# Layer 2's edges: the column numbers of two comparisons are read from a PSUM bank

### What is the reference?

```python
xt = (x @ g).reshape(n, K, -1)                       # K = 4
for k in range(K):
    msg = gw[:, k, None] * xt[src, k]
    agg = agg + jax.ops.segment_sum(msg, dst, num_segments=n)
agg = agg / deg[:, None]
```

### What was edited?

The numbers 0 to 127 (`k.iota`) and 0 to 159 (`k.steps`) are copied once, ahead of the first comparison, from SBUF into a PSUM bank of their own, and DVE's two comparisons read them there. The other operand (`drel`, `rel`) and the outputs stay in SBUF. Counts, order and waits of the comparisons are as before.

```diff
         drel_t = ps("g_drel_t", [P, 512])[0:z.NT, 0:P]
+        near = ps("g_near_dve", [P, 512])
+        numbers, steps = near[:, 0:W], near[:, W:W + WS]
...
-                        v.tensor_tensor(hot[u][:, :, :], k.iota[:, :].unsqueeze(1).to_broadcast([P, SUB, W]),
+                        v.tensor_tensor(hot[u][:, :, :], numbers.unsqueeze(1).to_broadcast([P, SUB, W]),
...
                 def expand():
-                    v.tensor_tensor(onehot[:, :, :], k.steps[:, :].unsqueeze(1).to_broadcast([P, SC, WS]),
+                    v.tensor_tensor(onehot[:, :, :], steps.unsqueeze(1).to_broadcast([P, SC, WS]),
...
                 count = n_windows(dve, k)
+                v.tensor_copy(numbers, k.iota[:, :])
+                v.tensor_copy(steps, k.steps[:, :])
+                dve.drain()
                 hots(0, 0, 0)
```

### Where does the old version spend its time?

One profiled execution on the slowest core, in us unless ns is written; L12 is line 12 of the kernel. 1 busy time (PEld: TensorE's weight loads), 2 busy tenths in 40 slices (PEclk: granted clock), 3 DMA queues, 4 the chain that ended last, 5 costly groups with the idle time before them and its releaser, 6 DMA issues. The chain is left out here.

```text
span 8641.9 us, 137472 instructions
## 1 busy us (share of the span) xinstructions
PE 5074.4 (59%) x48309; PEld 4266.3 (49%) x48310; DVE 5252.2 (61%) x9068; ACT 1647.2 (19%) x3235; POOL 4280.5 (50%) x4139
## 2 busy tenths in 40 slices
PE   2545444445454522233665535999985777777777
PEld 1333333333333322222555524999984666666665
DVE  5666666666666643444555556666664777777773
ACT  0111111111111100002111311000002333333333
POOL 3556655555566555440556533555431555555550
PEclk7767776677777766665667757999985999999885
DMA  3222222222222154451000311111112333333330
GB/s 100 83 87 87 73 86 82 87 72 87 82 87 79 50 102 97 95 84 54 25 23 23 92 37 24 26 25 26 24 18 65 95 96 98 102 96 95 95 98 8
DMA packets 385046, 597.44 MB, mean 69 GB/s; under 512 B 154736, under 2 KB 314532, under 8 KB 369636
## 3 DMA queue, kind: packets, MB, share of 16 engines
q1 hardware_dynamic: 241258, 470.49, 18.1%
q0 software_dynamic: 132896, 116.77, 6.5%
q10 hardware_dynamic: 10454, 4.04, 0.2%
HBM read 517.19 MB, written 211.55 MB: 84 GB/s over the span
## 5 line engine op out<-in xcount | busy, mean ns | idle before, releaser
L316 POOL DMA_INDIRECT pay_d<-row,place x1632 | 1695.6, 1039 | 1300.0 <-DVEq L517 748.3
L410 PE MATMUL win<-onehot,val 128*128 128x128 f32 x4998 | 798.0, 319 | 278.1 <-DVEq L517 240.8
L1767 PE MATMUL g_win<-g_hot,y_part 128*128 128x128 bf16 x14994 | 872.0, 220 | 133.5 <-DVE g_hot L1816 100.6
L2171 POOL DMA_INDIRECT m_from_src<-from_src_d,m_row x459 | 492.9, 1074 | 886.2 <-PE m_pre L2207 388.0
L1767 PEld LDWEIGHTS g_win<-g_hot,y_part 128*128 128x128 bf16 x14994 | 855.2, 98 | 149.0 <-DVE g_hot L1816 100.8
L410 PEld LDWEIGHTS win<-onehot,val 128*128 128x128 f32 x4998 | 715.1, 225 | 420.9 <-DVEq L517 295.3
L1747 POOL DMA_INDIRECT g_x<-xg_d,g_row x459 | 582.8, 1270 | 634.4 <-PE g_win L1767 429.4
L385 PE MATMUL pair<-hot_hi,hot_lo 128*128 128x392 bf16 (+3 forms) x1632 | 317.1, 365 | 867.4 <-DVE hot_hi L449 789.8
L510 DVE TENSOR_TENSOR onehot<-near_dve,drel 128x896 f32<-128x896 f32 x357 | 389.3, 1091 | 677.2 <-PE deg L414 533.3
L385 PEld LDWEIGHTS pair<-hot_hi,hot_lo 128*128 128x128 bf16 x1632 | 208.7, 134 | 1009.1 <-issue 491.1
L719 POOL DMA_INDIRECT r_x<-in_x,r_row x459 | 436.9, 952 | 435.2 <-PEq L759 246.6
(11 more groups left out here) (418 smaller groups left out, 11293.8 us busy)
## 6 DMA issues: line engine op xcount, KB each, us to landing
m_hot_t<-drow_d SPq DMA_DIRECT2D x52, 1568.0 KB
scan_d<-in_none SPq DMA_DIRECT2D x51, 1034.2 KB
lo_row<-lo_d SPq DMA_DIRECT2D x51, 1024.0 KB
m_grid<-pay_d SPq DMA_DIRECT2D x52, 882.0 KB
pay_d<-in_fill SPq DMA_DIRECT2D x51, 882.0 KB
grid<-pay_d SPq DMA_DIRECT2D x51, 882.0 KB
pay_d<-in_fill SPq DMA_DIRECT2D x51, 648.0 KB
row<-in_pay SPq DMA_DIRECT2D x51, 576.0 KB
```

Of the source, the lines that this page charges most:

```text
L316: pool.indirect_dma_start(a["pay_d"][:, :], bass.IndirectOffsetOnAxis(ap=place[j][:, c:c + 1], axis=0), row[j][:, c, :], None).then_inc(ro ...
L410: mm(win[:, :], val[u % 2][:, s, :], onehot[u % 2][:, s, :], start=(u == 0 and s == 0), stop=(u == NS - 1 and s == SUB - 1))
L1767: last = mm(win[:, h, 0:W], k.y[q][:, t, h * P:(h + 1) * P], hot[u][:, s, :], start=(t == 0 and q == 0), stop=(t == NT - 1 and q == 2))
L2171: pool.indirect_dma_start(ps_x[j][:, c, :], None, a["from_src_d"][:, :], bass.IndirectOffsetOnAxis(ap=row[j][:, c, AT_SRC:AT_SRC + 1].bitc ...
```

### How fast was the old version?

| | |
|---|---|
| median of 3 executions | 8581.65 us (8566.6 to 8618.8) |
| profiled execution, its own time | 8643.47 us |
| its span | 8641.9 us |
| mean granted TensorE clock | 0.759 |
| TensorE matmuls, whole program | 5074.4 us (59% of the span) |
| DVE | 5252.2 us (61%) |
| POOL | 4280.5 us (50%) |
| first to last `g_hot` comparison (layer 2's edges) | 5282.0 to 6430.4 us |

### What was predicted before the run?

The prediction took TensorE to bound layer 2's edges. Two copies (some 0.5 us) against at most 9.3 us of gather wait summed to between -10 and +1 us, giving 8578 us, range 8545 to 8612 us.

### Faster or slower?

The kernel now needs 1.8% more time.

The changed kernel takes 8755.82 us (median of 10 executions, 8664.79 to 8804.69), the kernel before 8586.01 us beside it (10 executions, 8550.31 to 8618.8): ratio 1.0178, 95% interval 1.0142 to 1.0214. The change makes the kernel slower, by some 153 us (0.0178 x 8586). The profiled execution took 8761.83 us, its span 8760.2 us.

A forecast was written before the change was run, and what follows sets the result against it.

The forecast's parts named there:

- TensorE is the bound of layer 2's edges: Layer 2's edges: in 280 us TensorE's matmuls are busy 274.27 us, DVE 188.62 us, POOL 146.77 us; both wait for TensorE.
- DVE gains nothing from the operand's place: Layer 2's comparisons: 1087 ns here, 1083 ns in layer 3 reading PSUM; 364 save about 1.5 us of slack.
- The two copies ahead of the stretch: Ahead of layer 2's first comparison: two copies on the path, some 0.5 us.
- POOL may gain about 150 us: Layer 2's gathers: if all 459 sank from the 1270 ns mean to the minimum, about 150 us of POOL's time.
- TensorE's 294 matmuls a block set the pace whatever POOL does: Layer 2's edges: TensorE's matmuls fix each block's time, so faster gathers bring at most 9.3 us.
- one wait of 9.3 us: Start of layer 2's stretch: the only wait for a gather, so at most 9.3 us to gain.
- The other side: Layer 2's edges: comparisons' traffic or faster gathers hold TensorE up; 1.7 us a block gives about 8670 us; chance 0.03.

### Why was the prediction wrong?

The prediction was 8578 us, between 8545 and 8612 us, and 94% sure of a time within 1% of before. The change made the kernel slower, 1.0178 times (1.0142 to 1.0214). **The main cause: with one operand in PSUM, DVE no longer slowed POOL's gathers, the gathers came in runs of one every 1.25 us, and such runs held TensorE, the bound of the stretch, up by 150 us: 129 us in gaps between its matmuls and 22 us at the lower granted clock.** With one gather let go for each used buffer for the first seven of a block's nine, all comparisons still on PSUM, and the last three of the nine moved under the f32 window matmuls, the ratio was 1.0001 (0.9962 to 1.004).

- *TensorE is the bound of layer 2's edges.* Right. That is why 150 us of its time came through whole: the stretch of these edges grew from 1148.4 to 1298.4 us.
- *DVE gains nothing from the operand's place.* Right: 1087 ns for a comparison before and after. The two copies ahead of the stretch, which the prediction put at some 0.5 us, took 295 and 317 ns, overlapping.
- *POOL may gain about 150 us.* Right: its gathers fell from 1270 to 963 ns, 141 us in 459. With the copies kept but the operands back in SBUF they took 1270 ns again, so it is the second SBUF operand that slowed them. A gather reads its row numbers from SBUF (`g_row`). The Trainium skill, "SBUF — State Buffer", section "Who interferes with whom", says that a DVE instruction with two SBUF inputs contends with a GpSimd instruction that reads SBUF, and one with at most one such input, outside some modes, does not; by that rule the gathers get faster here, and the trace agrees, 1270 against 963 ns.
- *TensorE's 294 matmuls a block set the pace whatever POOL does.* This is the step that failed. The prediction counted what waits for a gather (one wait of 9.3 us) and took POOL's pace for harmless otherwise. But in the changed kernel gathers cost TensorE time though it waits for none of them by a semaphore. From the third gather of a run at 1.25 us on, matmuls came in groups of four or five; gaps of 0.35 to 1.6 us between their starts sum to 162 us, 21 before, and the clock spent 44 us more at 1.2 GHz. In the profile this stands as "issue", with no releaser: 125.0 us against 31.9 us in TensorE's row.
- *The other side.* The prediction named it, "the faster gathers hold TensorE up", and gave it the right threshold, 1.7 us a block for 1%, but a chance of 3%. It came to 3 us a block. The kernel before had the sign already, in its first blocks, where the gathers follow each other closely:

```profile
5301.54 1.04 POOL L1747 DMA_INDIRECT g_x<-xg_d,g_row  x1 [0.30 <-issue]
5302.89 1.42 POOL L1747 DMA_INDIRECT g_x<-xg_d,g_row  x1 [0.30 <-issue]
...
5303.71 0.27 PE L1767 MATMUL g_win<-g_hot,y_part 128*128 128x128 bf16 x1 [1.05 <-issue]
5304.61 1.04 POOL L1747 DMA_INDIRECT g_x<-xg_d,g_row  x1 [0.30 <-issue]
5305.09 0.27 PE L1767 MATMUL g_win<-g_hot,y_part 128*128 128x128 bf16 x1 [1.12 <-issue]
```

Single matmuls, more than a microsecond of "issue" between them, gathers 1.3 to 1.7 us apart. The prediction does not use these lines. They show that gathers in a run can come with a TensorE that breaks up; they give no clean price, as the granted clock was at 1.2 GHz there too (from 5297.7 to 5311.3 us).

That DVE's reads of PSUM were the cause is ruled out twice: with them and paced gathers there was no loss, and without them, with nine gathers let go at once, the kernel of before lost 3.25% (ratio 1.0325, 1.0297 to 1.0354) in the same pattern. The bytes are ruled out as well: with 16 bytes a row in place of 272, and as many rows, the ratio was 1.0155 (1.0115 to 1.0196).

What stays open is by which way the gathers reach TensorE. The traces show that it is held in what the profile calls issue, and that its signals come late as well: a semaphore update usually follows the start of its `g_win` matmul by 0.23 us, but for 159 of the 357 matmuls that signal a used buffer the next update on record came more than 1 us after the start in the changed kernel, for 103 in the kernel before, and for one or two with paced gathers. Some 20 of the updates are missing from the first two records, so these counts are rough, and late signals alone did not cost the kernel before its pace. That some path of descriptors, signals or instructions is shared fits this, and was not tested. Nor was it tested why the f32 window matmuls showed no gap under three gathers in a row.

### What carries over to other kernels?

An engine that gets faster off the critical path may hurt the one on it without any semaphore between them: where a change frees POOL's indirect DMAs, ask how closely they will follow each other, and look in the trace for a stretch where they already do. An "issue" wait on the bounding engine that grows while its own instructions are unchanged is put beside the other engines' timelines, not taken for noise. A second SBUF operand of DVE had paced POOL by accident; where it goes, put the pace into the waits: one gather for each consumed buffer cost nothing here (ratios 1.0001 with PSUM operands, 1.0008 with SBUF operands).

### What did the runs show of the hardware?

- DVE comparisons of two SBUF operands stretched a 0.94 us gather to as much as 2.1 us; with one operand in PSUM the median was 947 ns, the longest 1.53 us. The comparisons took 1087 ns either way.
- Of gathers of 128 rows at one every 1.25 us, the first two of a run passed nearly freely (14 us of gaps in the changed kernel); from the third on, TensorE's bf16 matmuls stalled (136 us after the third and fourth). Under runs of three, in the kernel with PSUM operands and paced gathers, its f32 matmuls started at most 0.19 us apart, as without gathers. The bursts of nine lost 6.2% with PSUM operands, 3.25% with SBUF operands, whose gathers took 1136 ns in place of 994.
- The rows' length did not count: with 16 bytes a row the ratio was 1.0155, with 272 it was 1.0178.
- Behind gaps on TensorE the granted clock fell to 1.2 GHz: for 24 us of the stretch in the kernel before, 68 us in the changed kernel, 492 us in the burst with PSUM operands.
